# Both layers of a two-layer transformer kernel laid as one pipeline of sixteen batches

**Trace summary.** The page is one execution under the profiler, slowest core; times in us unless marked ns, Lnnn a source line. Parts: engine busy times, 40 slices in busy tenths (PEclk is TensorE's granted clock), DMA queues, the critical chain, the costliest instruction groups (busy, mean ns, idle before and its releaser), DMA issues.

```text
span 622.6 us, 10105 instructions
## 1 busy us (share of the span) xinstructions
PE 481.6 (77%) x3431; PEld 359.2 (58%) x3431; DVE 333.7 (54%) x938; ACT 239.1 (38%) x561; POOL 216.9 (35%) x284
## 2 busy tenths in 40 slices
PE   0165599999999799867788867956879999877455
PEld 0154377777767567644555644535679999654233
DVE  6947456665666101244666787625246666545171
ACT  0010255565656454310143433414235555534222
POOL 3990033333333200030334432586700000188830
PEclk9999889999999889955789998987669999987666
DMA  4019532232330023603010211212112221131120
GB/s 137 0 56 248 154 106 92 76 100 56 104 107 6 3 68 106 269 35 112 12 51 19 67 40 31 68 60 85 57 54 69 69 69 49 31 106 51 43 63 17
DMA packets 51296, 45.88 MB, mean 74 GB/s; under 512 B 4952, under 2 KB 46320, under 8 KB 51248
## 3 DMA queue, kind: packets, MB, share of 16 engines
q1 hardware_dynamic: 47568, 36.41, 20.0%
q0 software_dynamic: 2240, 4.53, 2.7%
q10 hardware_dynamic: 1440, 4.33, 1.8%
HBM read 26.24 MB, written 19.01 MB: 73 GB/s over the span
## 4 chain that ended last, share of the span: by engine, by line
PE 44%; DVE 16%; POOL 15%; issue 8%; DMA 8%; SPq 4%; ACT 3%; POOLq 0%; DVEq 0%; ACTq 0%
POOL xs L738 5%; PE ps_P L1462 4%; PE ps_N L1606 4%; DVE XN L967 4%; POOL PT L679 4%; PE ps_S L1443 4%; PE ps_P L1616 3%; PE ps_M L1684 3%; PE ps_M L1616 3%; PE ps_N L1413 3%; DMA scm<-MS 3%; DVE NM L1016 3%; POOL XN L747 2%; POOL GT L747 2%; PE ps_M L1540 2%
## 5 line engine op out<-in xcount | busy, mean ns | idle before, releaser
L808 ACT ACTIVATE PT<-ps_S 128x512 f32<-128x512 f32 x192 | 112.7, 593 | 128.8 <-PE ps_S L1443 128.1
L1016 DVE TENSOR_REDUCE NM<-ps_N 128x2 f32<-128x512 f32 (+1 forms) x192 | 127.8, 684 | 63.6 <-PE ps_N L1413 62.2
L679 POOL TENSOR_SCALAR_AFFINE_SELECT PT<-PT 128x512 f32<-128x512 f32 x128 | 78.4, 638 | 153.1 <-ACT PT L808 152.9
L1413 PE MATMUL ps_N<-STK 96*128 96x256 f32 (+1 forms) x256 | 107.8, 466 | 0.0
L1443 PE MATMUL ps_S<-STK 100*128 100x128 f32 (+5 forms) x352 | 91.4, 339 | 16.2 <-ACT PT L808 11.2
L1409 PE MATMUL ps_N<-maskb,identb 128*128 128x256 bf16 (+1 forms) x192 | 65.0, 339 | 24.5 <-DMA STK<-scr 14.7
L1462 PE MATMUL ps_P<-PT,VA 128*32 128x256 f32 (+1 forms) x1024 | 62.5, 368 | 24.5 <-POOL PT L679 24.3
L1443 PEld LDWEIGHTS ps_S<-STK 104*128 104x128 f32 (+1 forms) x352 | 64.1, 208 | 25.5 <-ACT PT L808 13.6
L1462 PEld LDWEIGHTS ps_P<-PT,VA 128*32 128x32 f32 x1024 | 29.2, 118 | 53.7 <-issue 26.6
L1413 PEld LDWEIGHTS ps_N<-STK 96*128 96x128 f32 x256 | 55.0, 215 | 5.8 <-issue 1.4
L721 POOL TENSOR_TENSOR ROT<-ROT 128x256 f32<-128x256 f32 (+1 forms) x16 | 11.3, 730 | 111.8 <-DVE ROT L1045 111.8
(11 more groups left out here) (193 smaller groups left out, 855.7 us busy)
## 6 DMA issues: line engine op xcount, KB each, us to landing
STK<-scr SPq DMA_DIRECT2D x96, 96.0 KB
scr<-XQ SPq DMA_DIRECT2D x24, 256.0 KB, 2.2
ROT<-in_L_ffn_W SPq DMA_DIRECT2D x16, 256.0 KB, 3.0
EW<-in_moe ACTq DMA_DIRECT2D x8, 512.0 KB, 6.7
scr<-XQ SPq DMA_DIRECT2D x24, 128.0 KB, 2.2
xs<-zero SPq DMA_DIRECT2D x1, 2496.0 KB, 13.3
GT<-xs SPq DMA_DIRECT2D x9, 256.0 KB, 2.9
ysl<-xd SPq DMA_DIRECT2D x9, 256.0 KB, 2.3
```

What stands on the lines that cost most here:

```text
L679: last = pool.affine_select(out=v, in_=v, compare_op=ALU.is_ge, fill=0.0, base=0, pattern=[[0, 4], [1, P]], channel_multiplier=-1)
L808: act.activation(PT[:, g, r, :], bank[s][:], ACT.Exp, scale=SCALE).then_inc(exp_ok, 1)
L1016: dve.tensor_reduce(NM[b % 2][:, h, qt, :].rearrange("q (p c) -> q c p", p=2)[:, slots[0]:slots[-1] + 1, :], bank[s][:].rearrange("q (c p ...
L1413: last = mm(s[:, 2 * w_ * i:2 * w_ * (i + 1)], stk[0:QK_ROWS, c, P * qt:P * (qt + 1)], stk[0:QK_ROWS, k_slots(L, c, 2 * h, 2), 0:w_], star ...
```

**Timings so far.**

| | us |
|---|---|
| median of 3 runs (lowest to highest) | 625.51 (624.49 to 629.99) |
| the profiled execution's own time | 624.4 |
| its span | 622.6 |
| PE / DVE / ACT / POOL busy | 481.6 / 333.7 / 239.1 / 216.9 |

**Computes.**

```python
xn = _layernorm(x, axis=-1)
x = x + _L0_attn_ref(xn, ...) + _L0_ffn_ref(xn, L0_ffn_Wr, L0_ffn_W1, L0_ffn_b1, L0_ffn_W2, L0_ffn_b2)
xn = _layernorm(x, axis=-1)
x = x + _L1_attn_ref(xn, ...) + _L1_ffn_ref(xn, ...)
# _L0_ffn_ref: top 2 of softmax(x @ Wr); slot of a token = its running count in (batch, expert), kept if under 40
#   buf[e, b, slot] = x;  h = relu(buf @ W1 + b1);  y = h @ W2 + b2;  out = sum of p * y[e, b, slot]
# attention: softmax(q k^T / sqrt(8), causal) v, per batch and head, then @ Wo + bo
# _L1_ffn_ref: sum over the top two experts of gate * (gelu(x @ up[e].T + up_b[e]) @ down[e].T + down_b[e])
```

**Modification.** One plan of 19 steps takes the sixteen (layer, batch) pairs in turn. Layer 0's tokens are dispatched in steps 1 and 2, four batches in each; its experts' loop follows step 2; the dispatch matrices are made a second time, in steps 3 to 10, where they are multiplied by the gates and turned. Combining, norm and routing of batch e for layer 1 stand in step e+4, one batch a step. The experts of layer 1 follow step 13, the scatter stands in steps 12 and 13, the gather in 14 to 16. The logits' correction and top two are now worked per batch. Layer 1's expert weights are fetched in steps 10 and 11, and the zeroing of the scatter's target follows layer 0's experts. At the start only four of sixteen tiles are normed before the first projection, the identity is loaded apart from the other constants, and the stacks' constant rows are filled later and in part by ScalarE.

```diff
-    for t in range(NB + 3):
-        a, b, c, d = (x if 0 <= x < NB else None for x in (t, t - 1, t - 2, t - 3))
+FFN_AFTER, MOE_AFTER = 2, 13
...
+    for t in range(2 * NB + 3):
+        a, b, c, d = (divmod(x, NB) if 0 <= x < 2 * NB else None for x in (t, t - 1, t - 2, t - 3))
+        g, e = (x if 0 <= x < NB else None for x in (t - 3, t - 4))
...
-        if L == 1 and t == 0:
-            plan += [(k, L, b) for k in ("py", "po", "px", "pl") for b in range(2)]
-        e, e2 = (2 * t, 2 * t + 1) if L == 1 and 0 < t < NB // 2 else (None, None)
...
+            if t == 1 and u == 0:
+                plan += [("cum",), ("keys",)]
...
+            if t in (1, 2) and u % 3 == 1:
+                ffn0("disp", 4 * (t - 1) + u // 3)
...
+            if t in (1, 2) and u % 3 == 2:
+                ffn0("dsm", 4 * (t - 1) + u // 3)
+                ffn0("dse", 4 * (t - 1) + u // 3)
+            if t in (10, 11) and u % 3 == 0:
+                plan.append(("ew", 4 * (t - 10) + u // 3))
...
+            if t == NB + 4 and u in (0, 1):
+                plan.append(("r1" + "cd"[u],))
+            if t == NB + 4 and u == 4:
+                plan.append(("rank",))
+            if t == NB + 4 and u == 5:
+                plan.append(("slots",))
+            if t == NB + 4 and u in (5, 8, 11):
+                plan += [("scat", i) for i in range(2 * (u // 3 - 1), 2 * (u // 3 - 1) + 2)]
+            if t == NB + 5 and u % 3 == 2:
+                plan += [("scat", i) for i in range((6, 9, 11, 14, 16)[u // 3], (6, 9, 11, 14, 16)[u // 3 + 1])]
+            if NB + 6 <= t < NB + 9 and u % 3 == 2:
+                k = 4 * (t - NB - 6) + u // 3
+                plan += [("back", i) for i in range(NT * k // 12, NT * (k + 1) // 12)]
...
             if u == 4:
-                add("py", e)
-                if L == 0:
-                    add("disp", b)
+                layer1("py", e)
+                ffn0("disp", g)
+                ffn0("gm", g)
...
-        if L == 1 and t == 6:
+        if t == FFN_AFTER:
+            plan.append(("ffn",))
+        if t == MOE_AFTER:
             plan.append(("moe",))
...
             def logits(b):
                 s = slice(2 * b, 2 * b + 2)
...
-                dve.tensor_copy(lg[:, s, :].rearrange("p a e -> p (a e)"), bank[f"M{b % 2}"][:, 0:2 * E1]).then_inc(lg1_ok, 1)
+                dve.wait_ge(rstdc_ok, b + 1)
...
+                for i in (2 * b, 2 * b + 1):
+                    last = dve.max(top[:, i, :], lg[:, i, :])
...
+            def first_norm():
+
+                dve.wait_ge(x0_in, 16)
+                moments(range(4), mv0_ok)
...
+                standardise(range(4))
+                dve.wait_ge(x_in, 16)
+                moments(range(4, NT), mv_ok)
...
+                low(0, 0)
+                dve.wait_ge(rstd_ok, 1)
+                standardise(range(4, NT))
```

More of the change, by code:

```diff
@@ L139, in attention_plan @@
                 add("hi", a)
-            if u == (0 if L == 0 else 1):
+            if a and u == a[0]:
                 add("lo", a)
+            if t == 0 and u < 2:
+                plan += [("xt", i) for i in ((1,), (2, 3))[u]]
+            if t == 1 and u == 0:
+                plan += [("cum",), ("keys",)]
+            if t == 3 and u == 0:
+                plan.append(("rcon",))
+            if t in (1, 2) and u % 3 == 1:
+                ffn0("disp", 4 * (t - 1) + u // 3)
             add("nat", b, u)
@@ L160, in attention_plan @@
                 add("norm", d)
-                if L == 0 and t == 0:
+                if t == 0:
                     plan += [("lg",), ("route",)]
[L163 to L176, removed]
+            if t == NB + 4 and u in (0, 1):
+                plan.append(("r1" + "cd"[u],))
@@ L269, in bank_uses @@
         return [(n, item) for n in MOE_BANKS]
+    if kind == "ffn":
+        return [(n, item) for n in FFN_BANKS]
     return []
@@ L360, in build, with late @@
         key = sb("key", [P, NT, E0])
[L361 to L367, removed]
+        LATE = sb("LATE", [P, 8448])
+        def late(at, n):
+            return LATE[:, at:at + n]
+        ys = late(0, 3 * P).rearrange("p (k c) -> p k c", k=3)
+        F_H = [late(1280 * i, HC * NSLOT) for i in range(2)]
+        GT = [late(2560 + 768 * i, 768).rearrange("p (k t) -> p k t", k=3) for i in range(2)]
+        xd = late(4096, NB * NSLOT).rearrange("p (b e n) -> p b e n", b=NB, e=E0)
+        DM = late(6656, TPB * NSLOT).rearrange("p (q e n) -> p q e n", q=TPB, e=E0)
+        GM = late(7296, TPB * NSLOT).rearrange("p (q e n) -> p q e n", q=TPB, e=E0)
         F_W = [ROT[i][:, :, :].rearrange("p a t -> p (a t)") for i in range(2)]
[L369 to L372, removed]
+        GMf = late(7296, 640)
         cmp = GMf[:, 0:NTILE * E1].rearrange("p (j e) -> p j e", e=E1)
@@ L377, in build @@
         pre = GMf[:, 544:544 + E1 * E1].rearrange("p (a b) -> p a b", b=E1)
[L378 to L387, removed]
+        Y1 = late(0, NT * C).rearrange("p (i c) -> p i c", c=C)
+        E_W1 = [late(2048 + 512 * i, 512) for i in range(2)]
+        E_W2 = [late(3072 + 512 * i, 512) for i in range(2)]
+        E_X = [late(4096 + 512 * i, 512).rearrange("p (j c) -> p j c", c=C) for i in range(2)]
+        E_H = [late(5120 + 512 * i, 512) for i in range(2)]
+        E_Y = [late(6144 + 512 * i, 512).rearrange("p (j c) -> p j c", c=C) for i in range(2)]
+        E_XT = [late(7168 + P * i, P) for i in range(2)]
+        gT = [LATE[0:E1, 7424 + 512 * i:7424 + 512 * (i + 1)] for i in range(2)]
         names = "N0 N1 S0 S1 P0 P1 M0 M1".split()
@@ L430, in build @@
         xs_in, ys_w = ([sem(f"{n}{i}") for i in range(2)] for n in ("xs_in", "ys_w"))
-        back_in = sem("back_in")
+        back_in = [sem(f"back_in{i}") for i in range(4)]
         et_full, et_ok, ew1_ok, ew2_ok, eu_full, eh_ok, ey_full, ey_ok, eu_in = (
@@ L438, in build @@
         out_sem = sem("out_sem")
[L441 to L447, removed]
+        prologue = [("xt", 0)]
+        plan = attention_plan()
         def seq(L, b):
@@ L583, in attention, with ffn @@
                         mrow(*item[1:])
[L586 to L603, removed]
+            def ffn():
+                with sp.Fori(2, E0 - 1, 2) as e0:
+                    for i in range(2):
+                        sp.wait_ge(y_full, e0 + (i - 1))
+                        sp.dma_start(F_W[i][:, 0:H0], w["L0_ffn_W1"][bass.ds(e0 + i, 1)].rearrange("a p n -> (a p) n"))\
+                          .then_inc(fw_in[i], 16)
+                        sp.dma_start(F_W[i][:, H0:].rearrange("p (m c) -> p m c", m=HC),
+                                     w["L0_ffn_W2"][bass.ds(e0 + i, 1)].rearrange("a (m p) c -> p (a m) c", p=P))\
+                          .then_inc(fw_in[i], 16)
             def load_group(g):
@@ L624, in moe @@
                     store_group(g)
-            at = plan1.index(("moe",))
-            attention(plan1[:at])
+            first = plan.index(("stack", 0, 0)) + 1
+            attention(plan[:first])
+            for e in range(2):
+                sp.dma_start(F_W[e][:, 0:H0], w["L0_ffn_W1"][e]).then_inc(fw_in[e], 16)
+                sp.dma_start(F_W[e][:, H0:].rearrange("p (m c) -> p m c", m=HC),
+                             w["L0_ffn_W2"][e].rearrange("(m p) c -> p m c", p=P)).then_inc(fw_in[e], 16)
+            at, to = plan.index(("ffn",)), plan.index(("moe",))
+            attention(plan[first:at])
+            ffn()
+            sp.wait_ge(va_ok, NV)
+            sp.dma_start(xs.rearrange("(j p) c -> p j c", p=P), zero[:, None, :].broadcast_to((P, NTILE, C))).then_inc(xs_zero, 16)
+            attention(plan[at:to])
             moe()
-            attention(plan1[at:])
+            attention(plan[to:])
             for tc in range(4):
@@ L768, in _, with ones_rows, copy_xt0 @@
         def _(act):
-            act.wait_ge(x_in, 16)
-            act.wait_ge(k_in, 16)
+            act.dma_start(WP[0][:], wp_d[0]).then_inc(w_in, 16)
+            act.dma_start(K[:, P:], table[:, P:]).then_inc(k_in, 16)
             act.dma_start(bvb[0][:], down_rows("L0_attn_bv", C)).then_inc(wo_in, 16)
             act.dma_start(bob[0][:], down_rows("L0_attn_bo", C)).then_inc(wo_in, 16)
-            for i in range(4):
+            def ones_rows(i):
+                act.activation(STK[i][QK_ROWS:ST_ROWS, KS:, :].rearrange("x (c r) t -> x c r t", r=4),
+                               K[QK_ROWS:ST_ROWS, None, CO_SEL:CO_SEL + 4, None].broadcast_to((ST_ROWS - QK_ROWS, 4, 4, T)), ACT.Copy)\
+                    .then_inc(ones_ok, 1)
+            def copy_xt0(i):
                 n = f"{'NNSS'[i]}{i % 2}"
@@ L862, in copy_xt, with ffn, expert_weights, gate_rows @@
                 act.activation(XT[:, T * b:T * (b + 1)], bank[f"M{b % 2}"][:, 0:T], ACT.Copy).then_inc(xt_ok, 1)
+            def ffn():
+                with act.Fori(0, E0 - 1, 2) as e0:
+                    for i in range(2):
```

(169 more changed lines are left out.)

233 lines of the change are left out of this document (105 added, 128 removed).

**After the run.** Faster: a run takes 13.8% less time than it did.

| | us |
|---|---|
| after, median of 4 runs (lowest to highest) | 541.81 (537.69 to 542.69) |
| before beside it, median of 4 runs | 627.49 |
| ratio, with its 95% interval | 0.862 (0.856 to 0.869) |
| span of the profiled execution, before and after | 622.6 and 541.0 |

The account below looks back on a forecast made before the run. TensorE was taken to bound layer 0's steady part, elsewhere chains of single items, with GpSimd and VectorE pacing routing and scatter; stage times from step 2 near 64 through second experts near 370, gather and drain gave 535 us, range 508 to 570.

Parts of the forecast that it names:

- layer 0's experts: First experts' loop, after step 2: predicted to take 38 us, as before, putting step 3 at about 122.
- steps 4 to 11: Eight mixed steps: 15.6 us layer-0 step plus one combination at 4.5, less moved dispatch product; 20 each, 160 together.
- start of step 2: Early layer 0: predicted to start near 64 us, where it started at 75.98 before.
- step 3: Step following layer 0's experts: predicted to start at about 122 us and take 16.
- routing up to the scatter: From step 12's start near 298 us: slots ready after 12 us instead of some 35, two routing parts having gone.
- scatter, landing, first load: Before layer 1's experts: about 54 us for the scatter with masks, then 6 for landing and loading.
- gather and masks: Steps 14 to 16, after layer 1's experts: bound by GpSimd, predicted at 20 us each.
- last drain: Draining at the kernel's end, after steps 14 to 16: predicted to add 25 us.
- The beginning: Kernel start: batch 1's low halves, at 55.41 us before, predicted to come about 12 us earlier.
- The way to a slower kernel: Mixed steps stretched beyond 31 us each by extra M0/M1 items and small VectorE operations: about 630 us; slower chance 0.01.
- crowding costs: Steps with two combinations: one took 24.90 us, exceeding a plain step by 9; half, 4.5, was taken per combination.
- The drain and the filling: Between the layers: the change removes layer 0's drain and layer 1's filling, about three steps.

**Why the prediction was right, and where its terms were off.**

The main cause: one pipeline for both layers has no drain and no filling between them, gives each of steps 4 to 11 one combination of layer 1, and routes and scatters earlier, so TensorE idles less and its granted clock is higher. That is worth 57.7 of the 86 us: the kernel before, given the new beginning alone, took 599.48 us, and the changed kernel 541.81. With the same 3431 matmuls TensorE's idle time fell from 141.0 to 82.2 us and its busy time from 481.6 to 458.8, which together are the 81.6 us that the span lost, the beginning's share included. Three arrangements make up the pipeline's part. With empty steps between the layers, two combinations of layer 1 in every other step, and routing and scatter in their old places all put back, while everything else of the change stayed, the kernel took 608.79 us; why that is 9.3 above 599.48 was not separated. The new beginning is the other part, 19.6 us when it was taken out of the changed kernel and 28.0 when it was put into the old one.

The forecast was 535 us, the measured time 541.81. Term by term, from the profiled execution (span 541.0):

| term of the sum | predicted us | measured us |
|---|---|---|
| start of step 2, at its first transposed scores | 64 | 56.4 |
| step 2 | 19 | 19.5 |
| layer 0's experts | 38 | 35.6 |
| step 3 | 16 | 21.8 |
| steps 4 to 11 | 160 | 165.4 |
| routing up to the scatter | 12 | 15.1 |
| scatter, landing, first load | 60 | 55.8 |
| layer 1's experts | 80 | 79.9 |
| gather and masks | 60 | 66.5 |
| last drain | 25 | 25.1 |

- **The beginning was undersized.** It was to bring batch 1's low halves 12 us earlier; they came at 35.55 us instead of 55.41, 19.9 earlier. The old norm took 23.54 us on the chain, the new one leaves 0.86 on it. With the old beginning alone put back, the experts of layer 0 started 19.7 us later and the kernel took 561.36 us.
- **Step 3 was mis-sized.** It was taken as a plain step of layer 0, 16 us, and took 21.8. TensorE was idle 3.2 us of it, 2.3 of them in one wait for VectorE, which scales layer 1's routing weights there. Behind the experts and this wait the clock stood at 0.50 from 116 to 118 us and had a mean of 0.92 over the step, whose 161 matmuls kept TensorE busy 18.58 us. In the next step it waited 1.4 us more for row maxima, which went to the transfer queue behind the operands of another batch.
- **The mixed steps came out close, in part by luck.** Steps 4 to 11 hold one combination of layer 1 each. The sum took 15.6 us for a plain step of layer 0 (one without a combination) and 4.5 for the combination, 20 together; they took 20.7, with TensorE busy 153.98 of 165.41 us at a clock of 1.00, so it is TensorE that bounds them, as the forecast had it for layer 0. But no full step of layer 0 in the kernel before took 15.6 us, which is about a slice of its page (622.6 / 40). Two of its layer-0 steps, each from first projection to first projection (start and end, length, busy time of PE, PEld, DVE, ACT, POOL, granted clock, DMA share, GB/s):

```profile
110.96:130.09 19.13, 17.61 (x164) 13.70 (x161) 11.74 (x24) 11.06 (x23) 6.10 (x9) 1.00 0.29 87
148.15:166.22 18.07, 17.45 (x165) 13.60 (x161) 11.73 (x24) 10.95 (x23) 6.10 (x9) 1.00 0.33 92
```

  Of such a step 1.24 us are the dispatch product, which the change moved away. In the kernel with paired combinations the one plain step at a clock of 1.00 took 16.99 us, and the four layer-0 steps of the changed kernel that hold one combination took 21.87, 19.23, 20.07 and 19.24, on average 20.1. By these a plain step was taken 1.4 us too short and a combination, at 3.1 us, 1.4 too long, and the two cancel. The way to a slower kernel, mixed steps stretched beyond 31 us by their extra items, did not come about.
- **That crowding costs was right, and its size was under-told.** The forecast took half of what a step with two combinations took beyond a plain one as the price of one, as if two cost twice one. With the combinations paired in four of the eight steps, and nothing else changed, the kernel took 579.4 us: the eight steps grew by 32.7 us, 17.4 of it idle TensorE, 15.3 the same matmuls busy for longer, at a clock of 0.84 to 0.91 in seven of the eight steps, where it had been 1.00. A pair costs more than twice a single one: in layer 0 the steps with a pair took 29.07 and 29.45 us, 12 above the plain 16.99, where a single combination adds 3.1. The second has too few units for its norm, and TensorE stands in order behind it.
- **The drain and the filling were right.** The forecast had the change remove them, about three steps. Three empty steps put back between the layers made 573.07 us, 31.3 more, about half of three steps of 20.7; layer 1's first two steps then ran at 0.50 and 0.59 of the clock.
- **The earlier scatter was right in kind.** It starts 15.1 us after step 12 does, where the forecast said 12. From its start to the first load of the experts' tiles it takes 55.8 us, nearly the 56.8 of before (398.23 to 455.04), bound by GpSimd (busy 39.84 of 55.84 us); the forecast's 60 counted the last scatter's landing twice, in 54 us for the scatter, which end with that landing at 452.07, and again in 6 us for landing and loading. With routing and scatter in their old places the kernel took 554.74 us, 12.9 more; of 22 us of delay at the experts some 10 came back behind them.
- **The gather was undersized by 6.5 us.** Three steps of 20, bound by GpSimd, were foreseen; from the experts' end to the last masked block it took 66.5. GpSimd is not alone on the chain of waits there: it waits for TensorE and ScalarE from the experts' end at 449.43 to its first mask at 464.27, and again from 493.44 to 501.19.

The errors lean both ways: a beginning 7.6 us better than foreseen, experts of layer 0 2.4 and a scatter 4.2 us shorter set against 21 us in step 3, the mixed steps, the routing and the gather. That the sum lies only 7 us under the result is partly luck.

The granted clock is the part that a sum of durations does not foresee. In the changed kernel it stands at 1.00 through the mixed steps, in the one with paired combinations between 0.84 and 1.00, and in the one with empty steps at 0.50, the lower of its two levels (1.2 of 2.4 GHz), where layer 1 begins. There TensorE was busy 0.83 of 3.50 us from 254.00 to 257.50, and the clock stood at 0.50 from 261.00 on; with paired combinations it was busy 1.19 of 3.50 us from 169.50 to 173.00, and the next projection, at 177.47, ran at half clock. The Trainium skill's page TensorE: Matmul & The Clock Gate says, in Part 1: The HAM clock gate, that "the default state is throttled, and activity releases the throttle"; the rows here agree, with 33 matmuls in 17.2 us at 0.50 and 1390 in 165.4 us at 1.00.

**What to carry to other kernels.**

When two passes of a pipeline follow each other, look at the granted clock in the drain and the filling: the empty steps are paid twice, as idle time (96.7 us instead of 82.2 with three of them put back) and as the same matmuls busy for longer (472.8 instead of 458.8). Spread dependent side work evenly, one piece a step with slack between its links; with two pieces in every other step TensorE, which takes its work in the plan's order, waited 11.1 us for normed tokens where it had waited 2.9 for the same eight pieces. Parts that share idle time don't add: three arrangements worth 31.3, 37.6 and 12.9 us singly were worth 67.0 together.

**What the hardware showed that was not expected.**

One VectorE operation, (x - mean) x rstd on 128x128 from and to the on-chip buffer, took up to thirteen times as long beside GpSimd's work. The instructions that write the normed tokens, kernel before and kernel after (duration min/median/max in ns, first and last start):

```profile
L967 DVE TENSOR_SCALAR XN<-X,mv,rstd x16: 1069/1116/4507, 13.7 to 36.2; 128x128 f32<-128x128 f32 x16
```

```profile
L990 DVE TENSOR_SCALAR XN<-X,mv,rstd x16: 337/340/346, 7.5 to 19.8; 128x128 f32<-128x128 f32 x16
```

In the kernel before, GpSimd filled the stacks meanwhile; its instructions that write the stacks there:

```profile
L646 POOL CAST STK<-consts x12: 1034/1038/1039, 18.2 to 38.1; 8x1024 fp32r<-8x1024 f32 x12
L643 POOL MEMSET STK<- x3: 4363/4364/4365, 13.8 to 30.7; 128x5120 f32 x3
```

The operation takes 340 ns with GpSimd waiting; beside GpSimd it took 1116 ns at the median, close to one of GpSimd's copies (1038), and 4507 at most, close to one of its memsets (4364). While the sixteen ran, from 13.74 to 37.28, GpSimd went through the three memsets and ten of the copies, which by their own rows are 23.5 us long, and the chain shows 23.54 us for the sixteen; with the old beginning in the one pipeline it was 23.54 again. Not every VectorE operation is held up: in the changed kernel the statistics of the tiles (128x128 in) took 276 ns at the median and 296 at most, though a memset of GpSimd ran from 8.68 to 12.18 beside some of them. The Trainium skill's page SBUF — State Buffer, in SBUF: two separate sides, calls the ports that GpSimd shares with some VectorE operations "an exclusive lock, not a bandwidth split": one operation waits until the other's whole instruction is over. The rows agree, since the lengths that VectorE shows are those of GpSimd's instructions. How much of the beginning's 20 us is this and how much the split norm was not separated.

The other surprise is how little a step gained by losing its combination. With the combinations paired, the four steps that have none took 16.99, 19.17, 20.78 and 22.86 us, 79.8 together, where the same four steps of the changed kernel, with one each, took 85.6. Only the first of them, at a clock of 1.00, was much shorter (16.99 instead of 21.87); the three that follow a pair ran at mean clocks of 0.87, 0.90 and 0.84, and the last was longer than with a combination in it (22.86 instead of 21.63).
